# Running the weighted-value matmuls of an eight-head attention once per four heads

### What is the reference?

```python
nx = _ln(x, ln1_g, ln1_b)
q = (nx @ wq + bq).reshape(b, s, H, HD).transpose(0, 2, 1, 3)   # H = 8, HD = 32, s = 1024
k = (nx @ wk + bk).reshape(b, s, H, HD).transpose(0, 2, 1, 3)
v = (nx @ wv + bv).reshape(b, s, H, HD).transpose(0, 2, 1, 3)
bias = jnp.where(adj_matrix > 0, 0.1 * edge_attr_matrix * adjf, -jnp.inf)[:, None]
scores = jnp.einsum('bhqd,bhkd->bhqk', q, k) / np.sqrt(HD) + bias
attn = jax.nn.softmax(scores, axis=-1)
out = jnp.einsum('bhqk,bhkd->bhqd', attn, v)
x1 = residual + (out.reshape(b, s, d) @ wo + bo)
```

### What was edited?

The weighing matmuls of a group are no longer spread over the four steps that follow the group, 16 to a step. All 64 run in one step, the second after the group is complete (n % 4 == 1), between that step's transposes and the next step's scores. The buffers, the waits inside `weigh`, the other engines' programs and the 64 matmuls behind the loop's end, for the last group, stay as they are.

```diff
--- before.py
+++ after.py
@@ -1373,8 +1373,9 @@
                 if n + 2 < STEPS:
                     scores(n + 2)
                 turn(n)
-                if n >= GROUP:
-                    weigh(n // GROUP - 1, n % GROUP)
+                if n >= GROUP and n % GROUP == 1:
+                    for part in range(GROUP):
+                        weigh(n // GROUP - 1, part)
                 if g > 0 and h == 5:
                     turn_raw(g - 1)
                 if g > 0 and h == 7:
```

### Where does the old version spend its time?

How to read it: one execution, slowest core, us unless ns; L and a number is a source line. 1 busy time by engine, 2 the same in 40 slices (tenths; PEclk the granted TensorE clock), 3 DMA queues, 4 the chain that set the end, 5 groups by cost and what they waited for, 6 DMA issues and landing times. The chain is left out here.

```text
span 522.0 us, 9669 instructions; the slowest of 8 cores (514.6 to 522.0 us)
## 1 busy us (share of the span) xinstructions
PE 458.9 (88%) x3720; PEld 390.7 (75%) x3720; DVE 361.9 (69%) x729; ACT 275.7 (53%) x469; POOL 182.5 (35%) x280
## 2 busy tenths in 40 slices
PE   1694599999999997789879987699998999999994
PEld 1483477777777775679677987589997899888984
DVE  3863479989898993853915688356886677667773
ACT  4352469888888884541306455144444355444551
POOL 3030033101101110560300177234677058822786
PEclk9996789999999999899999999699999999999999
DMA  6259821011005600100007650400000000000001
GB/s 156 76 115 205 176 60 41 3 41 43 24 20 164 171 3 2 31 1 0 1 0 225 248 174 30 114 9 1 0 1 2 0 2 1 0 1 3 21 21 41
DMA packets 18478, 29.08 MB, mean 56 GB/s; under 512 B 4736, under 2 KB 13568, under 8 KB 18432
## 3 DMA queue, kind: packets, MB, share of 16 engines
q1 hardware_dynamic: 18432, 28.46, 20.1%
HBM read 21.11 MB, written 1.05 MB: 42 GB/s over the span
## 5 line engine op out<-in xcount | busy, mean ns | idle before, releaser
L1404 DVE CUSTOM_DVE_ANT_0 heads_score<-heads_ps_s,bias_bias 128x1024 f32<-128x1024 f32 x64 | 78.1, 1222 | 26.9 <-PE heads_ps_s L1316 26.6
L1262 ACT ACTIVATE heads_prob<-heads_score,heads_row_min 128x1024 f32<-128x1024 f32 x64 | 73.6, 1150 | 24.1 <-DVE heads_row_min L1404 23.0
L1327 PEld LDWEIGHTS heads_ps_t<-ident,heads_prob 128*128 128x128 f32 x512 | 63.2, 147 | 10.0 <-issue 1.2
L1327 PE MATMUL heads_ps_t<-ident,heads_prob 128*128 128x128 f32 x512 | 70.0, 282 | 0.2 <-ACT heads_probT L1268 0.2
L1316 PE MATMUL heads_ps_s<-k_stack,q_stack 96*128 96x512 f32 x128 | 49.4, 471 | 12.5 <-DMA k_stack<-mask 6.6
L374 PE MATMUL att_ps_o<-att_v_hi,att_prob_hi 128*128 128x258 f32 x192 | 56.3, 293 | 3.9 <-DVE att_y L552 2.1
L933 POOL TENSOR_TENSOR bias_bias<-bias_bias,bias_edges 128x1024 f32<-128x1024 f32 x8 | 19.1, 2386 | 110.5 <-DVE bias_bias L919 110.5
L344 ACT ACTIVATE att_prob<-att_ps_t 128x512 f32<-128x512 f32 x48 | 26.1, 596 | 56.1 <-PE att_ps_t L446 55.8
L275 POOL TENSOR_TENSOR att_prob_lo<-att_prob,att_prob_hi 128x256 fp32r<-128x256 f32 x48 | 34.8, 747 | 57.6 <-ACT att_prob_hi L349 57.6
L376 PE MATMUL att_ps_o<-att_v_hi,att_prob_lo 128*128 128x258 f32 x192 | 54.1, 282 | 0.0
L375 PE MATMUL att_ps_o<-att_v_lo,att_prob_hi 128*128 128x258 f32 x192 | 54.1, 282 | 0.0
(11 more groups left out here) (303 smaller groups left out, 1157.3 us busy)
## 6 DMA issues: line engine op xcount, KB each, us to landing
bias_bias<-adj SPq DMA_DIRECT2D x8, 512.0 KB, 3.9
dir_adj_sb<-adj_turned SPq DMA_DIRECT2D x8, 512.0 KB, 4.4
mask<-adj SPq DMA_DIRECT2D x4, 1024.0 KB, 6.0
q_stack<-mask SPq DMA_DIRECT2D x12, 256.0 KB, 5.1
k_stack<-mask SPq DMA_DIRECT2D x12, 256.0 KB, 5.1
mask<-L_gnn_w SPq DMA_DIRECT2D x2, 1024.0 KB, 11.1
x_a<-x SPq DMA_DIRECT2D x4, 256.0 KB, 4.0
out<-x_a SPq DMA_DIRECT2D x8, 128.0 KB, 1.7
```

The costliest lines, as they stand in the source:

```text
L1262: act.activation(prob[n % 2][:], score[n % 3][:], ACT.Exp, bias=row_min[n % 3][:], scale=-1.0, accum_out=sums[g % 3][:, h:h + 1]).then_inc ...
L1327: mm = pe.transpose(ps_t[:, c * P:(c + 1) * P], prob[n % 2][:, c * P:(c + 1) * P], ident[:])
L1404: dve.tensor_tensor_reduce(score[n % 3][:], ps_s[n % 2][:], bias.bias[g % 2][:], 1.0, 3.0e38, ALU.add, ALU.min, row_min[n % 3][:]).then_in ...
```

### How long did it take before?

| what | value |
|---|---|
| time, median of 3 runs | 523.06 us (522.27 to 523.12) |
| profiled execution, its span on the slowest core | 522.0 us (the cores: 514.6 to 522.0) |
| TensorE matmuls busy | 458.9 us, 88% |
| VectorE busy | 361.9 us, 69% |
| ScalarE busy | 275.7 us, 53% |
| GpSimd busy | 182.5 us, 35% |
| loop of the attention, weighing matmuls from to | 66.7 to 202.3 us |
| mean granted TensorE clock of the slowest core | 0.959 |

### Did it help?

Slower: a run takes 2.6% more time than it did.

The kernel took 536.99 us (median of 4 runs, 536.01 to 537.71) against 522.66 us before: 1.0256 times as long (95% interval 1.0237 to 1.0275), 14.3 us slower.

A forecast was written before the change was run, and what follows sets the result against it. TensorE was taken to set the pace at 2.11 us per step, VectorE close behind at 1.88. With TensorE's 10 us lost, +6 us (long step) and +7 (side work) made +13, 12 likeliest: 535 us, range 523 to 543.

The forecast's parts named there:

- TensorE saves about 10 us of switches: Attention loop: TensorE sheds 3 x 0.23 = 0.7 us of switches per four steps, 10 us over 15 groups.
- The gain does not arrive: Attention loop: TensorE's 10 us do not reach the end, since three light steps of four run at VectorE's 1.88 us.
- The alternative: Attention loop: buffers even out the long step, TensorE stays the bound, its 10 us arrive, 513 us; chance of faster 0.18.
- +0.4 us per four steps, 6 us in all: Attention loop: 3 x 1.88 + 3.2 = 8.84 us against 8.44 per four steps, +6 us over 15 groups.
- The long step is long because the scores stand behind the matmuls: Fourth step: next scores stand behind 64 matmuls, coming 3.2 us after VectorE's previous eviction instead of 1.88.
- +7 us from the side work: VectorE's side work falls in steps it bounds; projection and raw transpose follow 64 matmuls: +1 us per eight steps, +7.

### Why was the prediction right?

Forecast were 535 us for the gathered weighing matmuls, in a range of 523 to 543, and a slower kernel; measured were 537.0 us against 522.7. The direction and the main mechanism inside the attention loop held: the long step and the side work eat more than the switches give back. Several terms of the sum were mis-sized, partly in opposite directions, and about 5 us arose in places that the forecast did not look at, so that the closeness of the number is partly luck.

**The main cause.** A step of the loop is what passes between two of VectorE's reductions. In the kernel before, TensorE set the pace, and each step took 2.11 us. After the change three steps of four have no weighing matmuls. They would cost TensorE 1.38 us each, but they stop at 1.74 us, VectorE's reduction and eviction one after the other. The fourth step holds all 64 matmuls, 1.88 us of them, and takes 3.39 us. TensorE alone would need 3 x 1.38 + 3.39 = 7.5 us for four steps instead of 8.46, 0.9 us less; but it idles 3 x 0.36 = 1.1 us at VectorE's floor, and the bare loop comes out at 8.62 us against 8.46. What makes it clearly slower is the side work. A middle tile of eight heads exceeds two bare groups (four steps each, without side work) by 1.05 us before (17.97 - 2 x 8.46) and by 2.37 us after (19.61 - 2 x 8.62): VectorE's average, mask, low part and residual cost 1.86 us there, because they fall in steps that VectorE bounds (2.32, 2.34, 2.08 and 2.08 us instead of 1.74), and the projection and the raw transpose another 0.52 us, because they stand behind the 64 matmuls (3.75 and 3.55 us instead of 3.39). Together the tile is 1.64 us longer, 0.32 from the bare groups and 1.32 from the side work, 8.2 us over five tiles; with the other three tiles the loop is 9.4 us longer (median of the cores). With the same 64 matmuls one step later, where the average and the residual lie in VectorE's wait and the projection and the raw transpose in light steps, a tile took 18.16 us and the kernel 526.6.

**TensorE saves about 10 us of switches.** It saves them, and somewhat more. The step of 64 was forecast at 1.89 us and took 1.88. But the saving was put at 0.7 us per four steps, with a light step of about 1.5 us; where nothing holds TensorE, a light step takes 1.38 us, which makes the saving 0.9 us. The gap of 0.20 us that TensorE's weight loads leave behind each run of weighing matmuls, and the 0.17 us ahead of it, now come once for 64 matmuls. The Trainium skill, "TensorEngine Tiling (Array Packing)", Key Properties, says that a change of the tiling mode drains TensorE; by that rule one enters and leaves the mode as seldom as one can, and the trace agrees that in the bare steps of the kernel before the gaps stand at those two places alone.

**The gain does not arrive.** Held: TensorE was idle for 1.7 us of 20 in the loop where it had no idle time, and with 32 matmuls in every second step two steps took 4.26 us against 4.23. The alternative, that the buffers even out the long step and 513 us result, did not come. The forecast named why: the second half of the transposes has to wait for VectorE's last eviction. The waits agree (between 80 and 200 us TensorE's weight loads for the transposes waited 12.6 us for those evictions), but no run gave the transposes a second PSUM buffer, so that this buffer is what stands in the way is argued and not shown. The Trainium skill, "Perfetto Trace Analysis", Matmul Optimizations, advises matmuls back to back in batches, because the engine scales its power with its use. In this loop the granted clock was 1.00 with and without the batches, so there was nothing of that kind to win.

**+0.4 us per four steps, 6 us in all.** The size was off: +0.16 us, about 2.4 us over 15 groups. The light step was taken as 1.88 us from a pair of rows in which VectorE seemed to wait for nothing. Undisturbed it is 1.74 us; in those rows, too, the reduction started only when the scores were there (their matmuls end at 122.34 us, it starts at 122.38), 0.14 us later than it could have, and the gap of 0.05 us that this leaves is too short to be listed as idle. The long step was taken as 3.2 us and is 3.39.

**The long step is long because the scores stand behind the matmuls.** This holds in part. With the next scores issued ahead of the 64 matmuls, VectorE waited for the transposes instead, 1.24 to 1.7 us, but a bare group took 8.30 us instead of 8.62, a middle tile 19.06 instead of 19.61, and the kernel 531.4 us instead of 537.0. So the order costs 0.32 us per group, and the rest of the long step comes with whatever stands behind the run. With 8.30 us the bare group is below the 8.46 of the kernel before; the 2.5 us of side work per tile, 1.05 before, are what still makes that kernel slower in the loop.

**+7 us from the side work.** The mechanism held, and the size: it costs 1.32 us more in each of the five middle tiles, 6.6 us, and by difference 9.4 - 2.4 = 7.0 us in the loop. Moving the run by one step took all of it away in the middle tiles (0.92 us of side work in a tile, 1.05 before).

**What was not forecast, +5 us.** Behind the last reduction the loop's end is 1.7 us longer. 1.09 us of it, the same on all cores, pass before the last tile's projection: behind their last transposes TensorE waits 0.53 us for the last eviction, where the kernel before still had 16 weighing matmuls and a transpose to do. The other 0.6 us belong to the clock. The third matmul of the last tile's projection, on core 0 before, and on core 0 after behind the row with the wait of 0.53 us:

```profile
201.47 0.28 PE L1305 MATMUL heads_ps_w<-heads_wo_hi,heads_attT_lo 128*128 128x256 f32 x1
```

```profile
209.46 1.08 PE L1342 MATMUL heads_ps_o<-heads_probT,v_heads 128*32 128x128 f32 x32 [0.53 <-DVE heads_probT L1411]
...
215.95 0.41 PE L1305 MATMUL heads_ps_w<-heads_wo_hi,heads_attT_lo 128*128 128x256 f32 x1
```

From the first of these six to the next layer's first matmul it takes 2.37 us on core 0 before and 2.97 after: by the third of the six the granted clock had fallen to the lower level, 1.2 GHz, on seven of eight cores after (on core 0 it was 0.55 between 215 and 217 us), and on one of eight before.

And the three following layers, whose instructions are unchanged, take 3.8 us more (median of the cores, in one execution of each kernel; 310.9 to 316.3 us before, 313.1 to 316.1 after). The windows of ten us from the next layer's first matmul on show where they first differ (columns: start and end, length, the busy time of PE, PEld, DVE, ACT and POOL, each with its count, then clock, DMA share and GB/s). Core 0 before:

```profile
203.50:213.50 10.00, 7.12 (x25) 5.89 (x25) 7.26 (x5) 6.32 (x5) 7.28 (x2) 0.74 0.25 41
213.50:223.50 10.00, 10.00 (x43) 8.01 (x44) 9.07 (x18) 4.17 (x7) 3.64 (x4) 1.00 0.00 0
```

Core 0 after:

```profile
218.30:228.30 10.00, 6.38 (x25) 5.41 (x25) 7.25 (x5) 6.32 (x5) 7.28 (x2) 0.81 0.28 41
228.30:238.30 10.00, 10.00 (x37) 8.13 (x38) 7.51 (x16) 3.45 (x5) 2.11 (x2) 0.83 0.00 0
```

In the second ten us the granted clock was 1.00 before and 0.83 after, that is partly at 1.2 GHz instead of 2.4: after, it had risen again (1.00 between 223 and 227 us) and fell a second time behind a stretch in which TensorE did nothing (0.50 between 229 and 231 us); before, TensorE had such a stretch too (211 to 213 us), and the clock stayed at 1.00. After, all eight cores show 0.83 there; before, seven show 1.00 and one 0.83, and that one's remaining layers take 316.3 us, the most of all. Over the same instructions the median core loses 1.6 us in this stretch and the other 2.2 us between 70 and 140 us behind the layer's first matmul. With the 64 matmuls one step sooner all eight cores show 0.83 there too, and the remaining layers take 1.6 us more than before. So 1.6 of the 3.8 us go with the lower clock; why it falls a second time behind this loop, and where the 2.2 us come from, is open, and no run was made for it. The forecast of 535 us came close partly because a loop that was over-estimated by about 3 us met 5 us that it had left out.

### What carries over to other kernels?

In a pipeline of two engines of almost the same pace, an interleaved filler can be worth more than its switches: gathering it saves the switches on one engine but puts all of its length into one step, while the other steps only fall to the second engine's floor. Before gathering, take per step the longer of the first engine's rest and the second engine's floor, and add the whole run once; here that is 3 x 1.74 + 3.4 = 8.6 us against 4 x 2.11 = 8.4, a small loss already. Then add the side work: what used to lie in the second engine's slack now lengthens steps that this engine bounds, and here that was the larger part, 1.32 of 1.64 us per eight steps. If work must be gathered, put the long step where the other engine has side work to do (10 us of the kernel's time between two neighbouring places here), and not where TensorE has some of its own.

### What did the runs show of the hardware?

A run of small matmuls (32 columns of weights, 128 moving) costs 0.57 us for 16, 1.01 for 32 and 1.88 for 64, so 0.44 us per 16 and 0.13 once; TensorE's weight loads stand still for 0.17 us ahead of such a run and 0.20 us behind it. Two of VectorE's instructions overlap a little when nothing holds the second: the reduction of 1.22 us is followed by the eviction after 1.14 us, and the eviction of 0.69 us by the next reduction after 0.60, which makes 1.74. A reduction that came 0.14 us late for want of its scores left a gap of only 0.05 us in the timeline and was not listed as waiting, where a gap of 0.16 us is, so that rows without an idle time are no proof of an engine at its limit. And the same matmul of the projection (128 columns of weights, 256 moving) took 0.28 us at the granted clock of 1.00 and 0.41 us at 0.50.
